# Key corners of two heads share one transpose and one 130-column product

### What does this kernel compute?

```python
# per layer: 16 heads of 64, window 32, n = 256 tokens, 8 batches
q, k = l2norm(q) * qs, l2norm(k) * ksc      # then rotary tables on both
# a query sees the keys of its own window of 32 and of the one before it
mask = (it < jb) | (it > jb + w) | (jb == -1)
sim = einsum('bhwie,bhwje->bhwij', bq, bk2) * 8.0
attn = softmax(where(mask, -big, sim), -1)
out = einsum('bhwij,bhwje->bhwie', attn, bv2)
x = out.reshape(b, n, 1024) @ Wo + x        # then the feed-forward
```

### Which lines change?

The keys of the first head are laid down as before (256 columns, then the other head's 256), and a further copy of 32 columns holds the second head's corner. In an odd step the probabilities then stand as own tile of one head, the corners of both heads beside each other, own tile of the other head. One transpose takes in 128 columns, of which 64 are the two corners, and one product multiplies it by v_c, a block of 130 columns that holds the corner values of both heads in rows and columns of their own and zeros elsewhere. DMA copies the corner values into v_c for each half of the heads in each batch. p_t is copied in one contiguous piece: 256 columns in an even step, 384 in an odd step (before: two pieces of 160). The key chunk of the first tile gets one more copy of 4 x 32 columns on ScalarE. The reloads of Wo and of the qkv weights stand elsewhere in the order of the DMA queue.

```diff
...
-        s_m = sb("s_m", [P, 4, 512])
-        p_e = sb("p_e", [P, 4, 512])
+        s_m = sb("s_m", [P, 4 * 2 * (P + LOCAL)])
+        p_e = sb("p_e", [P, 4 * 2 * (P + LOCAL)])
         p_t = sb("p_t", [P, 2, 512])
...
         qt_l = f_arena[:, 0:LP * S].rearrange("p (q s) -> p q s", s=S)
-        kt_l = f_arena[:, LP * S:3 * LP * S].rearrange("p (q e s) -> p q e s", e=2, s=S)
+        KW_L = 2 * S + LOCAL
+        kt_f = f_arena[:, LP * S:LP * S + LP * KW_L + P]
+        kt_l = kt_f[:, 0:LP * KW_L].rearrange("p (q s) -> p q s", s=KW_L)
...
         f_g = wg_arena[:, 0:NF * FT * P].bitcast(F32).rearrange("p (j n) -> p j n", j=NF)
+        v_c = sb("v_c", [P, LP, 2 * VW])
         kv_raw = turns[:, 0:3 * KV * HD]
...
-        A = Att("w_", GH, 2, 2)
-        B = Att("l_", LH, 3, 4)
+        A = Att("w_", GH, 2, 2, 512)
+        B = Att("l_", LH, 3, 4, 2 * (P + LOCAL), True)
...
                     t, mask = h % 2, masks[h % 2]
-                    w = mask.shape[1]
+                    w = mask[0].shape[1]
                     for e, (head, c) in enumerate(halves_of(h % a.H)):
                         nc.vector.tensor_tensor_reduce(
-                            out=s_m[:, h % a.ring, e * w:(e + 1) * w], in0=bank[B_S[t]][:, e * w:(e + 1) * w], in1=mask,
+                            out=a.s_m[:, h % a.ring, e * w:(e + 1) * w], in0=bank[B_S[t]][:, e * w:(e + 1) * w], in1=mask[e],
                             scale=scale(t, head), scalar=floor(head), op0=ALU.add, op1=ALU.min,
...
                 act.wait_ge(a.transposed.sem, a.transposed.after(it, h + 1 - a.ring))
-                t, (pad, w) = h % 2, spans[h % 2]
+                w, _ = spans[h % 2]
                 for e, (_, c) in enumerate(halves_of(h % a.H)):
                     act.wait_ge(a.masked.sem, a.masked.after(it, 2 * h + e + 1))
-                    o = e * (pad + w) + pad
-                    last = nc.scalar.activation(p_e[:, h % a.ring, o:o + w], s_m[:, h % a.ring, e * w:(e + 1) * w], ACT.Exp,
-                                                bias=row_min[:, c:c + 1], scale=-1.0)
+                    o = (1 - e if a.swapped else e) * w
+                    last = nc.scalar.activation(a.p_e[:, h % a.ring, o:o + w], a.s_m[:, h % a.ring, e * w:(e + 1) * w],
+                                                ACT.Exp, bias=row_min[:, c:c + 1], scale=-1.0)
                 last.then_inc(a.exped.sem, 1)
...
                     act.wait_ge(a.pv.sem, a.pv.after(it, i - 1))
-                    nc.scalar.activation(p_t[:, t, 0:2 * (pad + w)].rearrange("p (e n) -> p e n", e=2)[:, :, 0:w],
-                                         bank[B_T[t]][:, 0:2 * (pad + w)].rearrange("p (e n) -> p e n", e=2)[:, :, 0:w],
-                                         ACT.Copy).then_inc(done.sem, 1)
+                    nc.scalar.activation(p_t[:, t, 0:n], bank[B_T[t]][:, 0:n], ACT.Copy).then_inc(done.sem, 1)
                 if there(i) and sink:
...
+            def place_corners(z, it):
+                sp.wait_ge(lp_act.sem, lp_act.after(it * 2 + z, 5))
+                settle(sp)
+                for e in range(2):
+                    sp.dma_start(v_c[(2 - e) * LOCAL:(3 - e) * LOCAL, 4 * z:4 * z + 4, e * VW:(e + 1) * VW],
+                                 v_l[P - LOCAL:P, 0, HC * z:HC * z + HC, :].rearrange("p (q e) d -> p q e d", e=2)[:, :, e, :],
+                                 ).then_inc(v_moved[z].sem, 16)
+            def reload_wo(l, half, it):
+                sp.wait_ge(B.y.sem, B.y.after(it, (half + 1) * LP // 2))
+                settle(sp)
+                load_wo(l, half)
             def double(l, c, place):
...
                 fi, slot = chunk_of(l, c, place)
+                place_corners(1, it)
+                if place == "start":
+                    reload_wo(l, 1, it - 1)
                 if place != "first":
...
                     load_w1(l + 1)
-                    for half in range(2):
-                        sp.wait_ge(B.y.sem, B.y.after(it + 1, (half + 1) * LP // 2))
-                        settle(sp)
-                        load_wo(l + 1, half)
+                if place in ("first", "start"):
+                    reload_qkv(l)
+                place_corners(0, it + 1)
+                place_corners(1, it + 1)
+                if place == "last":
+                    return
+                place_corners(0, it + 2)
+                if place == "end":
+                    reload_wo(l + 1, 0, it + 1)
                 if place == "start":
-                    reload_qkv(l)
                     sp.wait_ge(f_res.sem, f_res.after(fi, 2))
...
                     load_w2(l)
-                if place == "first":
-                    reload_qkv(l)
+            sp.wait_ge(zeros.sem, 2)
+            place_corners(0, 0)
             all_layers(sp, double)
...
                         r = slice(HD * e, HD * e + HD)
-                        last = nc.scalar.activation(kt_l[r, 4 * z:4 * z + 4, e, ts], turned[r], ACT.Copy)
+                        last = nc.scalar.activation(kt_l[r, 4 * z:4 * z + 4, e * S + c % 2 * P:e * S + c % 2 * P + P], turned[r],
+                                                    ACT.Copy)
+                    if c % 2 == 0:
+                        last = nc.scalar.activation(kt_l[r, 4 * z:4 * z + 4, 2 * S:2 * S + LOCAL], turned[r, :, P - LOCAL:P],
+                                                    ACT.Copy)
                 last.then_inc(lt_act.sem, 1)
...
             nc.vector.memset(f_in[0:1, :, HD:DM].rearrange("p (b t) d -> p b t d", t=TT)[:, :, 0, :], 0.0)
-            nc.vector.memset(kt_l[HD:P, :, 0, :], 0.0)
-            nc.vector.memset(kt_l[0:HD, :, 1, :], 0.0)
-            for odd in (1, 3):
-                nc.vector.memset(p_e[:, odd, :].rearrange("p (e n) -> p e n", e=2)[:, :, 0:P - LOCAL], 0.0)
-            nc.vector.memset(p_t[:, 1, :].rearrange("p (e n) -> p e n", e=2)[:, :, P + LOCAL:2 * P], 0.0).then_inc(zeros.sem, 1)
+            nc.vector.memset(kt_l[HD:P, :, 0:S], 0.0)
+            nc.vector.memset(kt_l[0:HD, :, S:KW_L], 0.0)
+            nc.vector.memset(v_c[:, :, :], 0.0)
+            nc.vector.memset(p_t[:, 1, 2 * P + LOCAL:3 * P], 0.0).then_inc(zeros.sem, 1)
             def split_qkv(l, z):
...
-                    att_dve(dve, B, it, span(B, first, last), (mask_l[:, 0:P], mask_l[:, P:288]),
+                    att_dve(dve, B, it, span(B, first, last), ((mask_l[:, 0:P],) * 2, (mask_l[:, P:288], mask_l[:, 288:288 + P + LOCAL])),
                             lambda t, h: q_neg[:, t, h:h + 1],
-                            lambda h: 3.0e38, nothing, side, behind, False, B_SPANS,
-                            lambda i: fi is not None and i + e * LH in F_RELIEF)
+                            lambda h: 3.0e38, nothing, side, behind, False, B_SPANS, none)
...
                 p, t = h // 2, h % 2
-                lo, hi = t * (P - LOCAL), (t + 1) * P
-                return nc.tensor.matmul(bank[B_S[t]][:, 0:2 * (hi - lo)].rearrange("p (e n) -> p e n", e=2),
-                                        qt_l[:, p, t * P:(t + 1) * P], kt_l[:, p, :, lo:hi], start=True, stop=True)
+                lo, step, w = p * KW_L + t * (P - LOCAL), S + t * LOCAL, P + t * LOCAL
+                keys = kt_f[:, lo:lo + 2 * step].rearrange("p (e n) -> p e n", e=2)[:, :, 0:w]
+                return nc.tensor.matmul(bank[B_S[t]][:, 0:2 * w].rearrange("p (e n) -> p e n", e=2),
+                                        qt_l[:, p, t * P:(t + 1) * P], keys, start=True, stop=True)
             def tr(h):
-                t = h % 2
+                t, probs = h % 2, B.p_e[:, h % B.ring, :]
+                w = P + t * LOCAL
                 for e in range(2):
-                    for k in range(t + 1):
-                        o, c = (e * (t + 1) + k) * P, (e * (t + 1) + t - k) * P
-                        last = nc.tensor.transpose(bank[B_T[t]][:, o:o + P], p_e[:, h % B.ring, c:c + P], ident[:, :])
+                    c = 0 if e == 1 else 2 * w - P
+                    last = nc.tensor.transpose(bank[B_T[t]][:, e * P:(e + 1) * P], probs[:, c:c + P], ident[:, :])
+                if t == 1:
+                    last = nc.tensor.transpose(bank[B_T[t]][:, 2 * P:3 * P], probs[:, P - LOCAL:2 * P - LOCAL], ident[:, :])
                 return last
-            def pv(h):
+            def pv(h, it):
                 h %= LH
                 p, t = h // 2, h % 2
+                if t == 1:
+                    if p % (LP // 2) == 0:
+                        moved = v_moved[p // (LP // 2)]
+                        pe.wait_ge(moved.sem, moved.after(it, 32))
+                    nc.tensor.matmul(bank[B_O][:, 2 * VW:4 * VW], p_t[:, t, 2 * P:3 * P], v_c[:, p, :], start=True, stop=False,
+                                     skip_group_check=True)
                 for e in range(2):
-                    for k in range(t + 1):
-                        c = (e * (t + 1) + k) * P
```

(44 more changed lines are left out.)

### What did one profiled run look like?

How to read it: one execution, slowest core, us unless ns; L and a number is a source line. 1 busy time by engine, 2 the same in 40 slices (tenths; PEclk the granted TensorE clock), 3 DMA queues, 4 the chain that set the end, 5 groups by cost and what they waited for, 6 DMA issues and landing times.

```text
span 3640.2 us, 93225 instructions
## 1 busy us (share of the span) xinstructions
PE 3385.2 (93%) x23496; PEld 2876.3 (79%) x23496; DVE 2477.2 (68%) x8983; ACT 2708.4 (74%) x6677; POOL 1786.8 (49%) x2082
## 2 busy tenths in 40 slices
PE   7999999999999699998999999999999999999996
PEld 6888888888888488877887878887887778887885
DVE  4666666566665577777777767776778767777775
ACT  5676766766766588887878878877788877887874
POOL 0000000000000577777677767776777777777672
PEclk9999999999999699999999999999999999999998
DMA  3001000010101000000000000000000000000000
GB/s 106 36 37 40 37 38 37 37 38 37 40 37 57 19 5 5 3 11 26 4 4 8 28 8 4 8 28 7 3 3 11 25 8 4 8 28 7 4 4 15
DMA packets 62375, 78.95 MB, mean 22 GB/s; under 512 B 30070, under 2 KB 41972, under 8 KB 60916
## 3 DMA queue, kind: packets, MB, share of 16 engines
q1 hardware_dynamic: 61940, 74.13, 5.9%
HBM read 24.85 MB, written 1.05 MB: 7 GB/s over the span
## 4 chain that ended last, share of the span: by engine, by line
PE 63%; issue 10%; POOL 9%; ACT 8%; DVE 7%; ACTq 1%; DMA 1%; DVEq 0%; POOLq 0%; SPq 0%
PE bank L1442 9%; PE bank L1415 9%; PE bank L1516 7%; PE bank L447 6%; PE bank L1499 5%; PE bank L1422 5%; PE bank L1326 4%; PE bank L1328 4%; PE bank L1327 4%; POOL r_s L770 3%; PE bank L1507 3%; PE bank L1491 3%; PE bank L439 3%; POOL rinv L772 2%; PE bank L1536 2%
## 5 line engine op out<-in xcount | busy, mean ns | idle before, releaser
L506 ACT ACTIVATE p_e<-s_m,row_min 128x128 f32<-128x128 f32 (+2 forms) x2560 | 954.3, 425 | 7.3 <-DVE row_min L463 2.9
L463 DVE CUSTOM_DVE_ANT_0 s_m<-bank,mask_l,q_neg 128x128 f32<-128x128 f32 (+1 forms) x1536 | 498.2, 361 | 376.3 <-PE bank L1499 352.3
L522 ACT ACTIVATE p_t<-bank 128x256 f32<-128x256 f32 (+2 forms) x1024 | 462.7, 452 | 353.4 <-PE bank L1422 244.5
L1516 PEld LDWEIGHTS bank<-v_both,p_t 128*128 128x128 f32 x4608 | 597.3, 192 | 119.2 <-ACT p_t L522 77.4
L772 POOL TENSOR_TENSOR rinv<-sfl,neg_half 128x8 f32<-128x8 f32 x384 | 682.8, 1778 | 0.0
L1516 PE MATMUL bank<-v_both,p_t 128*128 128x65 f32 x4608 | 613.6, 269 | 49.9 <-ACT p_t L522 38.6
L463 DVE CUSTOM_DVE_ANT_0 s_m<-bank,mask_w,sink_g 128x128 f32<-128x128 f32 (+1 forms) x1024 | 387.6, 415 | 398.0 <-PE bank L1415 396.7
L545 POOL TENSOR_TENSOR row_sink<-row_min,rows_b 128x4 f32<-128x4 f32 x256 | 50.9, 199 | 1075.0 <-DVE row_min L463 1075.0
L770 POOL TENSOR_TENSOR r_s<-turns 128x512 f32<-128x512 f32 x384 | 518.5, 1350 | 30.7
L1499 PE MATMUL bank<-f_arena 128*128 128x256 f32 (+1 forms) x1536 | 510.2, 414 | 14.1 <-issue 13.5
L1415 PE MATMUL bank<-turns 128*128 128x256 f32 (+1 forms) x1024 | 414.2, 486 | 0.2 <-issue 0.2
(11 more groups left out here) (153 smaller groups left out, 6943.2 us busy)
## 6 DMA issues: line engine op xcount, KB each, us to landing
w_stage<-wr_arena SPq DMA_DIRECT2D x40, 384.0 KB, 2.6
raw<-in_wqkv SPq DMA_DIRECT2D x7, 1536.0 KB, 6.1
w_stage<-wr_arena SPq DMA_DIRECT2D x40, 256.0 KB, 2.3
w_stage<-wg_arena SPq DMA_DIRECT2D x24, 384.0 KB, 2.6
w_stage<-wg_arena SPq DMA_DIRECT2D x24, 256.0 KB, 2.3
wo_l<-in_wo_l SPq DMA_DIRECT2D x12, 256.0 KB, 3.1
f_in<-x_cur SPq DMA_DIRECT2D x24, 128.0 KB
f_in<-x_cur SPq DMA_DIRECT2D x24, 127.0 KB
```

Source lines behind the costliest of these rows:

```text
L463: nc.vector.tensor_tensor_reduce(out=s_m[:, h % a.ring, e * w:(e + 1) * w], in0=bank[B_S[t]][:, e * w:(e + 1) * w], in1=mask, scale=scale( ...
L506: last = nc.scalar.activation(p_e[:, h % a.ring, o:o + w], s_m[:, h % a.ring, e * w:(e + 1) * w], ACT.Exp, bias=row_min[:, c:c + 1], scale ...
L522: nc.scalar.activation(p_t[:, t, 0:2 * (pad + w)].rearrange("p (e n) -> p e n", e=2)[:, :, 0:w], bank[B_T[t]][:, 0:2 * (pad + w)].rearrang ...
L1516: last = nc.tensor.matmul(o_ps(e, t), p_t[:, t, c:c + P], v_l[:, t - k, 2 * p + e, :], start=(k == 0), stop=(k == t))
```

### How fast was the old version?

| | before |
|---|---|
| median of 3 runs | 3639.32 us (3637.88 to 3642.22) |
| the profiled execution: its own time | 3642.16 us |
| its span in the profile | 3640.2 us |
| PE (TensorE, products) busy | 3385.2 us, 93% |
| PEld (its weight loads) busy | 2876.3 us, 79% |
| ACT (ScalarE) busy | 2708.4 us, 74% |
| DVE (VectorE) busy | 2477.2 us, 68% |
| POOL (GpSimd) busy | 1786.8 us, 49% |
| chain that ended last | PE 63%, issue 10%, POOL 9%, ACT 8%, DVE 7% |
| granted TensorE clock, mean | 0.985 |

### What happened to the run time?

Run time stayed within half a per cent, down by 0.48%.

The changed kernel takes 3,622.42 us (median of 5 runs, 3,620.63 to 3,628.56) against 3,639.55 us before (median of 5 runs too, so not quite the 3,639.32 of 3 runs): a ratio of 0.9952, with a 95% interval of 0.9938 to 0.9967. That is 17 us off, where 56 us were forecast. The profiled executions of the two span 3,619.4 and 3,640.2 us.

What follows compares the result with a forecast made beforehand. TensorE, 92% busy in the local layers, was taken as the nearest limit but not the only one. Its 50 to 75 us saving less ScalarE's 5 to 15 was written as 40 to 65 off: 3,583 us, range 3,545 to 3,620.

Steps and rivals of the forecast that it cites:

- TensorE sheds 0.31 us in an odd step: Local attention layers: fewer transposes and value products save about 0.11 + 0.20 us per odd step, 119 us over 384 pairs.
- a product of 130 columns costs hardly more than one of 65: TensorE's value products in odd steps: 0.22 us estimated for 130 columns, against 0.21 us for a product of 65.
- "under half" of it, 50 to 75 us, lies on the path: Products and transposes are 23% and 13% of the local layers, but 10.9% and 5.2% of their chain; so 50 to 75 us.
- ScalarE gets 47 us dearer, 5 to 15 us of it on the path: Odd p_t copy, 320 to 384 columns, adds 22 us; 96 extra key copies of 0.26 us add 25 us.
- the DMA copies of the corners cost nothing: DMA copies of v corners in the local layers are needed many steps after issue, so they add no time.
- The sum: TensorE's saving on the path less ScalarE's added cost there, written as 40 to 65 us off the kernel.
- The way to a slower time: ScalarE delays projections and turned chunks, its 47 us on the path, TensorE's saving all but 20 us waits: about 3,666 us; slower 0.06.
- where the layers begin: The six local attention layers were taken as the last 2,080 us of the span.

### Why the forecast got the direction and missed the size

The forecast said 3,583 us, 56 us off, with a range of 3,545 to 3,620; it came to 3,622, 17 us off. The main cause: in the steps in which q and k are rotated, the rotation on VectorE and GpSimd sets the pace, so TensorE's saving there turned into idle time. With the rotation cut to two of eight heads on both engines, the same change was worth 73 us instead of 17. A second cause, worth about 11 us, is TensorE's clock, which fell more often once TensorE had less work ahead of a gap.

The work repeats every pair of batches, 24 times, in 32 steps (two heads and one tile of queries each); steps are named below by their number in the pair. A step's length is a median over 22 pairs.

- **That TensorE sheds 0.31 us in an odd step, 119 us in all.** Somewhat too much. In one pair of batches, of 16 odd steps, TensorE's busy time fell from 92.05 to 87.81 us, 0.27 us a step, 102 us over 24 pairs; over the whole kernel it fell by 93 us, which includes the slower clock. That a product of 130 columns costs hardly more than one of 65 was right: where TensorE doesn't wait, the next instruction started 0.22 us after it, and 0.39 us after two products of 65.
- **That "under half" of it, 50 to 75 us, lies on the path (the chain of waits that ended last).** This step failed. The share of the chain was used as if every step held the same mix. The time fell in only 12 of a pair's 32 steps, by 1.98 us, 47 us over 24 pairs; three steps, two of them where a burst of rotation begins, grew by 0.55 us together, and 34 us were left, a third of what TensorE shed. Of the 16 steps in which VectorE rotates 13 kept their time to about 0.01 us: the stretch of steps 3 to 6, which holds three of them, takes 10.28 us before, 10.26 after, and 10.27 with the corner left out of TensorE altogether, with VectorE busy 10.1 us each time. Leaving the corner out saved 96 us more of TensorE and 22 us of the kernel. The average over the layers, TensorE 92% and VectorE 72%, hid this, since VectorE's load comes in bursts. The Trainium skill, Perfetto Trace Analysis, section Optimization Strategy, says that the most-contended engine can change over time within a kernel and that gaps are to be looked at within one such regime. By that rule, the trace agrees: before the change VectorE is busy 98% of steps 3 to 6 and 62% of steps 23 to 28.
- **The clock.** The forecast had no term for it. The steps by themselves would have left 34 us; the measured 17 us (21 us between the two profiled executions) are less by about what the clock costs. The changed kernel ran 48 us of the layers at 1.2 GHz, the one before 24. TensorE has a gap ahead of the feed-forward's first gate block; the clock fell behind it in seven pairs after the change and in one before, at about 1.6 us each. With this gap filled by four products on constants all seven falls were gone, and the changed kernel's time fell to 3,611 us, 11 us less.
- **That ScalarE gets 47 us dearer, 5 to 15 us of it on the path.** Wrong in size, and it didn't cause the miss. The odd copy of p_t covers 288 columns, not 384, and got cheaper, 432 to 405 ns, where 57 ns more were forecast; the key copy takes 0.26 us as estimated. ScalarE's busy time rose by 4 us. Without the key copy the kernel took 3,625 us, no less than with it.
- **That the DMA copies of the corners cost nothing.** No wait of TensorE for them is in the trace; they landed within 3.4 us and were needed 20 us or more after their issue. They weren't taken out by themselves.
- **The sum.** 50 to 75 less 5 to 15 is 35 to 70 us, not the 40 to 65 that were written; the 17 us lie outside either.
- **The way to a slower time**, ScalarE's whole 47 us on the path, didn't come up; leaving its key copy out gained nothing.

The forecast's error in where the layers begin, 1,560 us instead of 1,193, changes little: over 2,440 us the products and transposes are 20% and 11% of the layers, and the chain's 10.9% and 5.2% are still about half.

How the hold is shared between the engines is known in part. With the rotation cut on VectorE alone, the changed kernel took 3,528 us, 94 of the 131 us that cutting it on both engines gave; GpSimd's own instructions got shorter with that cut (its sum of 128x512 from 1,351 to 1,282 ns), so the 94 us aren't all VectorE's length. The other 37 us, which GpSimd's cut gave on top, fall into steps 10 to 13 and 23 to 28. In steps 10, 11 and 12, before the change and after, the engine that is busy for all but 0.1 us is VectorE, ScalarE, and both of them. Cutting the rotation on both engines in the kernel before took steps 10 to 13 from 14.47 to 13.12 us.

What stays open is step 13, in which TensorE alone is busy throughout and which shrank by only 0.03 us; why three steps grew; and whether the 37 us are GpSimd's own length or waits of others for it.

### What carries over to other kernels?

Before a saving on one engine is priced, cut the loop into its steps and look in each at which engine has no idle time; expect the saving only in the steps in which that is the engine that gets less work. Here a step kept its length to 0.01 us while TensorE, the busiest engine over the layers, got less to do: another engine held it. And a saving on TensorE that lengthens its gaps can cost clock: a few products on constants, in a gap that was slack anyway, gave 11 us back here.

### What did the hardware show that was not expected?

- A stretch of TensorE at 1.2 GHz followed a gap of 1.15 us (five times) or 1.87 us (twice), with one of 0.54 us behind it, in seven of 24 pairs in the changed kernel, and a gap of 1.53 us once before, where TensorE was idle about 0.35 us less there. In the other pairs the same gaps had no such stretch behind them, so the gap's length alone doesn't tell when the clock falls.
- Four float32 products of 128 columns in that gap made all seven go away, and the kernel with more work was the faster one, 3,611 against 3,622 us.
- In the Windows view TensorE looked busy 95% of steps 3 to 6 before the change (9.80 of 10.28 us) and wasn't the limit: with 1.23 us less work, 8.57 us, the stretch took the same time. Here TensorE's busy time overstated how near it was to setting the pace; its weight loads were busy 8.32 of 10.28 us.
- GpSimd's instructions of unchanged shape took less time when VectorE's rotation was cut to a quarter: its sum of 128x512 1,282 ns instead of 1,351, its power of 128x8 1,674 instead of 1,802.
